# Decoder with eight stages on one core: another order in the masked attention, merged state-scan instructions, and the expert LayerNorm's affine part moved to the next stage

**Trace summary.** How to read it: one execution, slowest core, us unless ns; L and a number is a source line. 1 busy time by engine, 2 the same in 40 slices (tenths; PEclk the granted TensorE clock), 3 DMA queues, 4 the chain that set the end, 5 groups by cost and what they waited for, 6 DMA issues and landing times. The chain is left out here.

```text
span 6403.0 us, 177617 instructions
## 1 busy us (share of the span) xinstructions
PE 5101.1 (80%) x62372; PEld 3029.1 (47%) x62372; DVE 4850.3 (76%) x10259; ACT 3337.4 (52%) x4888; POOL 3342.2 (52%) x3199
## 2 busy tenths in 40 slices
PE   6999999999999985887858866999856657777880
PEld 3444344444444333665655534666645446666440
DVE  5999999999999974997973265677758828888334
ACT  4666666666666653565722212444446627777440
POOL 4444454444445222665615473555546629888443
PEclk9999999999999996998978977999978859999995
DMA  1111111111111122211124531000011022222443
GB/s 49 49 47 46 51 44 50 43 50 44 50 48 43 49 66 64 58 46 40 42 58 119 128 107 33 18 16 17 12 35 35 27 57 73 73 73 72 130 132 106
DMA packets 620501, 368.28 MB, mean 58 GB/s; under 512 B 67337, under 2 KB 601292, under 8 KB 619852
## 3 DMA queue, kind: packets, MB, share of 16 engines
q1 hardware_dynamic: 598652, 333.12, 18.8%
q0 software_dynamic: 11648, 21.26, 1.6%
q10 hardware_dynamic: 9552, 5.58, 0.3%
HBM read 204.83 MB, written 66.85 MB: 42 GB/s over the span
## 5 line engine op out<-in xcount | busy, mean ns | idle before, releaser
L1419 ACT ACTIVATE mb_dA<-ps,mb_a_neg 128x1024 f32<-128x1024 f32 x1008 | 1124.0, 1115 | 809.6 <-PE ps L1177 795.7
L1856 DVE TENSOR_TENSOR mb_m<-mb_dA,ps 128x352 f32<-128x352 f32 x2016 | 950.4, 512 | 0.0
L1865 DVE TENSOR_TENSOR ps<-mb_m,ps 128x352 f32<-128x352 f32 x1984 | 944.7, 521 | 0.0
L1160 PE MATMUL ps<-mb_m,mb_ident 128*32 128x320 f32 x7936 | 741.7, 446 | 8.5 <-DVE mb_m L1849 1.6
L1209 PE MATMUL ps<-mb_m,mb_cz 128*32 128x256 f32 x8064 | 622.7, 380 | 34.4 <-issue 20.6
L1849 DVE TENSOR_TENSOR mb_m<-mb_dA,ps 128x320 f32<-128x320 f32 x1008 | 483.0, 479 | 97.5 <-PE ps L1160 80.5
L1192 PE MATMUL ps<-mb_ur,mb_bl 64*128 64x256 bf16 x4032 | 388.7, 271 | 53.6 <-DVE mb_m L1856 50.6
L1177 PE MATMUL ps<-mb_ur,mb_sel 64*128 64x256 bf16 x4032 | 396.6, 275 | 21.7 <-DMA mb_ur<-mb_pc 12.4
L1209 PEld LDWEIGHTS ps<-mb_m,mb_cz 128*32 128x32 f32 x8064 | 255.3, 110 | 327.5 <-issue 53.3
L1715 POOL TENSOR_TENSOR mb_ys<-mb_ys,mb_cbu 128x256 f32<-128x256 f32 x64 | 47.0, 734 | 535.3 <-ACT mb_ys L1516 534.3
L1177 PEld LDWEIGHTS ps<-mb_ur,mb_sel 64*128 64x128 bf16 x4032 | 114.9, 94 | 383.7 <-issue 236.7
(11 more groups left out here) (507 smaller groups left out, 13264.5 us busy)
## 6 DMA issues: line engine op xcount, KB each, us to landing
mb_ur<-mb_pc SPq DMA_DIRECT2D x768, 64.0 KB
mb_bl<-mb_pc SPq DMA_DIRECT2D x576, 64.0 KB
ef_w<-in_ef_w SPq DMA_DIRECT2D x35, 514.5 KB
mx_w<-in_mx_w SPq DMA_DIRECT2D x39, 384.0 KB
moe_made<-mx_y SPq DMA_DIRECT2D x39, 256.0 KB
ea_wqk<-in_ea_wqk SPq DMA_DIRECT2D x70, 129.0 KB
ea_wvo<-in_ea_wvo SPq DMA_DIRECT2D x70, 128.5 KB
ea_x<-hidden SPq DMA_DIRECT2D x280, 32.0 KB, 2.1
```

Source lines behind the costliest of these rows:

```text
L1160: mm = nc.tensor.matmul(out[c:c + 32], weights[:, c:c + 32], moving, start=start, stop=stop, skip_group_check=not grouped)
L1419: nc.scalar.activation(dA[:, t % RING].rearrange("p (g n) -> p g n", g=2), ps[:, DT:DT + 2, :], ACT.Exp, scale=a_neg[:, 0:1]).then_inc(dA_ ...
L1856: nc.vector.tensor_tensor(m[:, t % RING, cols], dA[:, t % RING, cols], state(u, t - 1, cols), ALU.mult).then_inc(md_ready.sem, 1)
L1865: nc.vector.tensor_tensor(h, m[:, t % RING, cols], h, ALU.add).then_inc(hd_ready.sem, 1)
```

**Timings so far.**

| what | value |
|---|---|
| time, median of 3 runs | 6367.59 us (6364.3 to 6377.52) |
| the profiled execution: its time, its span | 6404.64 us, 6403.0 us |
| busy, share of the span | PE 80%, DVE 76%, ACT 52%, POOL 52% |
| state scan, DVE, mean of one: 320 columns, 352 multiply, 352 add | 479, 512, 521 ns |
| masked attention, DVE idle before the mask product, in all | 42.9 us |
| masked attention, DVE L821 (zeros marked), mean | 2696 ns |
| expert attention, POOL L711 and L714 (affine), mean | 727, 728 ns |
| expert FFN, POOL L3793 and L3795 (affine), mean | 1269, 1270 ns |

**Task.**

```python
x = _layernorm(x + L0_attn(x))            # a selective state scan and a gated MLP
x = _layernorm(x + L0_xattn(x, ctx, pos)) # causal attention with rope
x = _layernorm(x + L0_ffn(x))             # attention, then a sparse mixture of 8 experts
x = _layernorm(x + L1_attn(x))            # grouped-query attention
x = _layernorm(x + L1_xattn(x, ctx, mask))
x = _layernorm(x + L1_ffn(x))             # 4 encoder layers as experts, top 2 per sequence
```

```python
# the state scan of L0_attn, over 64 time steps
h = dA * h + dt_t[..., None] * B_t[:, None, :] * x_t[..., None]
y_t = jnp.einsum('ben,bn->be', h, C_t)

# L1_xattn
score = einsum('bhqd,bhkd->bhqk', q, k) / sqrt(8)
score = score * mask
score = where(score == 0, -1e9, score)
alignment = softmax(score, axis=-1)

# L1_ffn, one expert
x = _layernorm(x + o, n1w, n1b)                 # o: attention of the expert
ff = relu(x @ l1w.T + l1b) @ l2w.T + l2b
return _layernorm(x + ff, n2w, n2b)
```

**Patch.** In the masked attention, TensorE computes the scores of quad j + 2 in period j, behind the value projection, where it computed those of quad j + 1 at the period's beginning. VectorE does the mask product ahead of `finish` of an older quad and marks the zeros behind it, as a function of its own. SyncE asks for a quad's mask rows ahead of a store instead of behind it. In the state scan, VectorE's two pieces of 352 columns become one of 704. In the expert attention, the affine part of the LayerNorm and the load of its rows are gone; the expert FFN applies it twice: ScalarE to the transposed tokens, as scale and bias of the copy from PSUM, and GpSimd to the tokens themselves, for the residual, with two instructions on a chunk. The rows come with the FFN's own weights.

```diff
@@ attention8, sync
                     if plan:
-                        sp.wait_ge(affined.sem, affined.at(i - 4))
+                        sp.wait_ge(scaled.sem, scaled.at(i - 4))
...
-                        sp.dma_start(ln_rows[:, u].rearrange("p a d -> p (a d)"), w["ln"][bass.ds(e, 1)].to_broadcast(
-                            [128, 256])).then_inc(wt_loaded.of(u), 16)
...
-                        sp.wait_ge(finished.sem, finished.at(i))
+                        sp.wait_ge(scaled.sem, scaled.at(i))
                     sp.dma_start(tiles_of(x_out, i, 2), y[:, u]).then_inc(y_stored.of(u), 16)
 
                 def step(k, u):
+                    if mask is not None and live(k + 4):
+                        late(k + 4, u)
                     store(k, u)
-                    if live(k + 4):
+                    if mask is None and live(k + 4):
                         late(k + 4, u)
@@ attention8, tensor
-                    if live(j + 1):
+                    if mask is None and live(j + 1):
                         scores(j + 1, one)
...
                     if live(j):
                         project_v(j, u)
+                    if mask is not None and live(j + 2):
+                        scores(j + 2, (u + 2) % 4)
                     if live(j - 1):
                         values(j - 1, past, 1)
@@ attention8, gpsimd
-                def affine(i, u):
-
-                    pool.wait_ge(scaled.sem, scaled.at(i))
-                    if plan:
-                        pool.wait_ge(wt_loaded.of(u), wt_loaded.at(i, u))
-                    nc.gpsimd.tensor_tensor(y[:, u], y[:, u], row_pair(ln_rows[:, slot(u), 0]), ALU.mult).then_inc(
-                        affined.sem, 1)
-                    pool.wait_ge(affined.sem, affined.at(i, 1))
-                    nc.gpsimd.tensor_tensor(y[:, u], y[:, u], row_pair(ln_rows[:, slot(u), 1]), ALU.add).then_inc(
-                        affined.sem, 1)
-
                 def period(j, u):
                     two = (u + 2) % 4
-                    if tail == "affine" and live(j - 3):
-                        affine(j - 3, (u - 3) % 4)
@@ attention8, vector
+
+                def mark_dead(i, u):
+
                     dve.wait_ge(masked.sem, masked.at(i))
-
                     nc.vector.scalar_tensor_tensor(p[:, u], p[:, u], 0.0, p[:, u], ALU.is_equal, ALU.subtract).then_inc(
                         s_masked.sem, 1)
...
+                    if mask is not None and live(j + 1):
+                        mask_scores(j + 1, one)
                     if mask is not None and live(j - 2):
                         finish(j - 2, two)
                     if mask is not None and live(j + 1):
-                        mask_scores(j + 1, one)
+                        mark_dead(j + 1, one)
@@ mamba
         PE_PART = slice(704, 1024)
-        DVE_PARTS = [slice(0, 352), slice(352, 704)]
+        DVE_PART = slice(0, 704)
...
-                def decay_part(i, u, t, g):
+                def decay_part(i, u, t):
                     if t > 1:
-                        dve.wait_ge(hd_ready.sem, hd_ready.at(i, 2 * (t - 2) + g + 1))
-                    cols = DVE_PARTS[g]
-                    nc.vector.tensor_tensor(m[:, t % RING, cols], dA[:, t % RING, cols], state(u, t - 1, cols),
+                        dve.wait_ge(hd_ready.sem, hd_ready.at(i, t - 1))
+                    nc.vector.tensor_tensor(m[:, t % RING, DVE_PART], dA[:, t % RING, DVE_PART], state(u, t - 1, DVE_PART),
                                             ALU.mult).then_inc(md_ready.sem, 1)
 
-                def add_part(i, u, t, g):
-                    if g == 0:
-                        dve.wait_ge(ub_done.sem, ub_done.at(i, t + 1))
-                    dve.wait_ge(md_ready.sem, md_ready.at(i, 2 * (t - 1) + g + 1))
-                    cols = DVE_PARTS[g]
-                    h = state(u, t, cols)
-                    nc.vector.tensor_tensor(h, m[:, t % RING, cols], h, ALU.add).then_inc(hd_ready.sem, 1)
+                def add_part(i, u, t):
+                    dve.wait_ge(ub_done.sem, ub_done.at(i, t + 1))
+                    dve.wait_ge(md_ready.sem, md_ready.at(i, t))
+                    h = state(u, t, DVE_PART)
+                    nc.vector.tensor_tensor(h, m[:, t % RING, DVE_PART], h, ALU.add).then_inc(hd_ready.sem, 1)
...
                         decay_pe_part(i, u, t)
                         if t >= 2:
-                            add_part(i, u, t - 1, 0)
-                            add_part(i, u, t - 1, 1)
+                            add_part(i, u, t - 1)
...
-                        decay_part(i, u, t, 0)
-                        decay_part(i, u, t, 1)
+                        decay_part(i, u, t)
@@ expert_ffn
-        w = st.sb("w", [128, DEEP, 1029])
-        ln = st.sb("ln", [128, DEEP, 2, 128])
+        w = st.sb("w", [128, DEEP, 1031])
+        ln = st.sb("ln", [128, DEEP, 4, 128])
...
                     sp.dma_start(ln[:, u].rearrange("p a d -> p (a d)"), dram["ef_ln"][bass.ds(e, 1)].to_broadcast(
-                        [128, 256])).then_inc(loaded.of(u), 16)
+                        [128, 512])).then_inc(loaded.of(u), 16)
...
-                    nc.scalar.copy(tT[:, u % 2], ps[:, 6, :]).then_inc(turn_taken.sem, 1)
+                    nc.scalar.activation(tT[:, u % 2], ps[:, 6, :], ACT.Identity, scale=w[:, u, 1029:1030],
+                                         bias=w[:, u, 1030:1031]).then_inc(turn_taken.sem, 1)
...
+                def affine_in(i, u):
+
+                    pool.wait_ge(turn_done.sem, turn_done.at(i))
+                    nc.gpsimd.tensor_tensor(tk[:, u], tk[:, u], row(u, 2), ALU.mult).then_inc(skip_ready.sem, 1)
+                    pool.wait_ge(skip_ready.sem, skip_ready.at(i, 1))
+                    nc.gpsimd.tensor_tensor(tk[:, u], tk[:, u], row(u, 3), ALU.add).then_inc(skip_ready.sem, 1)
+
                 def chunk(i, u):
+                    if not is_last(i):
+                        affine_in(i + 1, (u + 1) % DEEP)
                     pool.wait_ge(mv_ready.sem, mv_ready.at(i))
...
                     dve.wait_ge(back_done.sem, back_done.at(i))
+                    dve.wait_ge(skip_ready.sem, skip_ready.at(i))
```

More of the change, by code:

```diff
@@ L194, in attention8 @@
                           (bo[:, 0], bcast_rows(w["bo"]))]
-        if tail == "affine":
-            ln_rows = st.sb("ln_rows", [128, WS, 2, 128])
         if rope:
@@ L222, in attention8 @@
         wl_loaded = st.slot_signal("wl_loaded", 2, slots=4)
-        wt_loaded = st.slot_signal("wt_loaded", 2, slots=4)
+        wt_loaded = st.slot_signal("wt_loaded", 1, slots=4)
         x_loaded = st.slot_signal("x_loaded", 4 if plan else 1, slots=4)
@@ L263, in attention8 @@
         scaled = st.counter("scaled", 2)
-        affined = st.counter("affined", 2)
-        finished = affined if tail == "affine" else scaled
         S_ps = ps[:, 0:4, :]
@@ L748, in _ @@
                         period(4 * r + u, u)
-                for j in range(HI, LAST + 2):
+                for j in range(HI, LAST + 1):
                     period(j, j % 4)
@@ L1033, in mamba @@
         mp_ready = st.counter("mp_ready", T - 1)
-        md_ready = st.counter("md_ready", 2 * (T - 1))
+        md_ready = st.counter("md_ready", T - 1)
         hp_ready = st.counter("hp_ready", T - 2)
-        hd_ready = st.counter("hd_ready", 2 * (T - 2))
+        hd_ready = st.counter("hd_ready", T - 2)
         y_summed = st.counter("y_summed", T - 1)
@@ L1183, in products @@
                         if t >= 2:
-                            pe.wait_ge(md_ready.sem, md_ready.at(i, 2 * (t - 1)))
+                            pe.wait_ge(md_ready.sem, md_ready.at(i, t - 1))
                         else:
-                            pe.wait_ge(md_ready.sem, md_ready.at(i - 1, 2 * (T - 2 + t)))
+                            pe.wait_ge(md_ready.sem, md_ready.at(i - 1, T - 2 + t))
                         if tl == 0:
@@ L1206, in contract @@
                     pe.wait_ge(mp_ready.sem, mp_ready.at(i, t))
-                    pe.wait_ge(md_ready.sem, md_ready.at(i, 2 * t))
+                    pe.wait_ge(md_ready.sem, md_ready.at(i, t))
                     for pr in range(4):
@@ L1417, in decay @@
                     act.wait_ge(dt_done.sem, dt_done.at(i, t))
-                    act.wait_ge(md_ready.sem, before(md_ready, i, t, 2))
+                    act.wait_ge(md_ready.sem, before(md_ready, i, t))
                     nc.scalar.activation(dA[:, t % RING].rearrange("p (g n) -> p g n", g=2), ps[:, DT:DT + 2, :], ACT.Exp, scale=a_neg[:, 0:1]).then_inc(
@@ L3648, in expert_ffn @@
         shifted = st.counter("shifted")
+        skip_ready = st.counter("skip_ready", 2)
         def w1(u, f):
@@ L3785, in _, with row @@
             def _(pool):
+                def row(u, n):
+                    return ln[:, u, n].rearrange("p (a d) -> p a d", a=1).to_broadcast([128, 4, 128])
+                def affine_in(i, u):
[3 more added lines that the diff above has]
```

(19 more changed lines are left out.)

**Effect.** Faster: a run takes 1.4% less time than it did.

| | kernel before | changed kernel |
|---|---|---|
| time, median | 6368.43 us (4 runs, 6364.3 to 6377.52) | 6279.23 us (4 runs, 6273.89 to 6289.03) |
| ratio | 1 | 0.9855, 95% interval 0.9843 to 0.9868 |
| span of the profiled execution | 6403.0 us | 6280.2 us |
| instructions | 177617 | 172165 |

The account below looks back on a forecast made before the run. Four stages run one after the other, so differences add, with VectorE pacing the scan and the DMA queue the expert attention: 10 + 45 + 35 - 7 = 83 us faster, so 6285 us, range 6230 to 6345.

Parts of the forecast that it names:

- Masked attention, forecast 45 us: Masked attention: mask product first fills VectorE's output-projection wait, mask asked for earlier; 13.3 to 11.9 us a quad, 45 us over 32.
- Expert attention, forecast 35 us: Expert attention: the DMA queue repeats every 9.73 us and loses the LayerNorm rows' 0.51 us issue; 35 us over 70 quads.
- State scan, forecast 10 us: State scan: merged instructions save 0.06 us twice a step, less lost overlap; about 0.01 us a step, 10 us over 1008.
- the new dependence: State scan: multiply directly behind the add it reads runs with a 0.03 us gap instead of about 0.08 us overlap.
- The strongest way to a slower kernel: State scan: dependent add and multiply expose 0.1 us more, 1008 steps lose 100 us, about 6385 us; slower given 0.09.
- Expert FFN, forecast -7 us: Expert FFN: GpSimd gains two 1.27 us instructions a chunk, coming to about TensorE's 7.65 us; 7 us charged as a loss.

**Why the prediction was right, and where its terms were off.**

The kernel is 89.2 us faster, and two stages give most of it. The masked attention became 42.2 us shorter, since VectorE's mask product left the loop that goes through the output projection; that works only with the scores and the mask rows asked for earlier, too. The expert attention became 33.4 us shorter, since SyncE's DMA queue issues one DMA fewer per quad. The scan gave 20.4 us, and the FFN took 2.1 us.

**Masked attention, forecast 45 us, measured 42.2 us.** The prediction filled VectorE's wait for the output projection with the mask product and expected 11.9 us a quad in place of 13.3. The mechanism came: the residual add's wait for the output projection fell from 49.6 to 16.0 us, and a quad takes 11.8 us in the mean where it took 13.1. With VectorE's old order alone put back, that wait was 67.3 us. VectorE is now busy for 11.1 of the 11.8 us, so little is left to fill. The size of the term was right, but no working led to its 11.9 us, so some luck is in it. What the prediction did not see is that the three edits of this stage are no sum; it has no word of the early scores. With any single one of them undone, 31.6 us (VectorE's order), 37.6 us (the early scores) or 61.7 us (the early mask request) of the stage are back, 130.9 us in all where the three together give 42.2. With the product first, it stands where scores and mask must already be there: with late scores it waits 55.4 us for them, with a late request 96.3 us for the DMA, and the stage is then at 464.6 and 488.7 us. The late request is even worse than the kernel before (469.2 us), for the rows are asked for 0.6 us behind the store of an older quad, which itself waits for the end of that quad's way through the pipeline.

A first look at the waits of the kernel before misleads here: VectorE had waited only 3.2 us for the scores, and someone who read that row alone would have left the early scores out.

**Expert attention, forecast 35 us, measured 33.4 us.** The prediction priced the removed DMA issue at 0.51 us, 70 times, and gave GpSimd's two removed instructions nothing. With the DMA alone put back the stage took 730.1 us (the kernel before 730.6 us). With GpSimd's two instructions alone put back, 1.45 us of work a quad, it took 698.7 us against 697.2 us. So all of the gain is the queue's, within the 1.5 us. The Trainium skill, "DMA: Bandwidth & Descriptors", section Issuing engines are not separate DMA queues, says that issuing from several engines only saves the time that a sequencer takes to initiate the DMA, which it calls usually small beside the DMA itself. The trace agrees on the size: 0.52 us from this issue to the next, and 2.7 us (median) from issue to landing for a store of 128 KB in the same round. Small as it is, it counted in full here: nine issues and six look-ups of addresses in a table made a round of 9.73 us, and one issue was worth 33 us.

**State scan, forecast 10 us, measured 20.4 us.** The prediction took a start (0.06 us) off twice a step and charged the new dependence, and spread the rest, 0.01 us, over all 1008 steps. This step failed in where the gain arises, and its size was half of the measured. In the plain steps there was none: 2.123 us before, 2.125 us after. The distances between starts show the terms. Two adds of 352 columns take 0.862 us and one of 704 takes 0.798 us when something independent follows; for the multiplies it is 0.862 and 0.805 us. So the two starts save 0.064 and 0.057 us. When the multiply follows that reads the add's result, the distance is 0.922 us, so the dependence costs 0.124 us, where the prediction had 0.11. With only the adds merged the plain step took 2.192 us, 0.069 us more than before: the dependence is paid, only one start is saved, and the two multiplies start 0.438 us apart instead of 0.431.

The gain came where something else stands between add and multiply or where VectorE waits anyway. In the four steps of a chunk with an output instruction in that place, the step went from 2.321 to 2.192 us: 0.129 us, 63 times, is 8.1 us. The other 12.3 us come from steps in which VectorE waits for other engines. In the typical chunk, seven such steps are together 1.04 us shorter, and in the last three chunks less than 0.3 us; and VectorE's idle time before the first instruction of a step fell from 97.5 to 84.8 us over the stage. Why these waits shrink was not tried and stays open. The strongest way to a slower kernel, a dependence that costs 0.1 us more than estimated, did not come: it cost 0.01 us more.

**Expert FFN, forecast -7 us, measured -2.1 us.** The direction was right. The prediction had GpSimd come to about TensorE's 7.65 us a chunk; its busy time came to 6.25 us. The 2.54 us more a chunk went into a wait for VectorE's statistics (110.9 us before, 7.8 us after), and a chunk takes 7.66 us as before, with TensorE busy for 274 of the stage's 297 us. The 2.1 us lie at the stage's start, where the first statistics come 1.9 us later.

The sum of the forecasts was 83 us; the two errors (10 us in the scan, 5 in the FFN) pull in the same direction, and the masked attention's 3 us and the expert attention's 2 us against it. That makes 93.9 us by the stages of the two traces, 4.7 us more than the 89.2 us between the medians. Single executions spread by more than that, 13 us in the kernel before and 15 us in the changed one, so the rest is not traced to a stage.

**What to carry to other kernels.**

In a software pipeline, price an edit by the loop that it takes work out of, not by the wait rows of one instruction: moving an operation to the head of a period only pays if all that it reads is moved ahead too, and a part of such a change can be slower than none: with two of the three edits, without the early mask rows, the masked attention was 19.5 us longer than with none. Count a DMA queue's issues as the busy time of an engine: where the queue's round equals the stage's period, one issue fewer can be worth more than work on the compute engines. Here one issue of 0.5 us a quad was worth 33 us, and 1.45 us of GpSimd's work a quad was worth 1.5 us. Before merging instructions, see what stands between a producer and its reader: in the scan, two adds and two multiplies of half the length, in an order in which no instruction reads the result of the one right before it, were as fast as one long add and one long multiply that reads its result.

**What the runs showed of the hardware.**

In the scan, a VectorE instruction that waits for nothing starts 0.08 to 0.09 us ahead of the end of the one before it; one that reads the result of the instruction before starts 0.03 us behind its end. The dependent pair costs 0.124 us, twice the 0.057 to 0.064 us of one more start. The Trainium skill, "VectorE: DVE Perf Modes", section Rules for kernel authors, advises to minimise the number of operations and not the semaphores. In this scan the count fell from five to three instructions a step and the plain step stayed at 2.12 us; the measurement decides.

The marking of zeros in the masked attention reads two SBUF operands (L809). It took 2.26 us with GpSimd's normalisation done, and 3.39 us when it began while that still ran. Timeline of both engines in the changed kernel:

```profile
4861.78 2.26 DVE L809 SCALAR_TENSOR_TENSOR x_p<-x_p 128x2048 f32<-128x2048 f32 x1
...
4870.02 3.62 POOL L678 TENSOR_TENSOR x_p<-x_p,x_rec 128x2048 f32<-128x2048 f32 x1
...
4872.40 3.39 DVE L809 SCALAR_TENSOR_TENSOR x_p<-x_p 128x2048 f32<-128x2048 f32 x1
```

GpSimd's instruction ends at 4873.64, 1.24 us behind VectorE's start, and VectorE's is 1.13 us longer. In 18 of the stage's 32 quads the marking starts while a GpSimd instruction of 3.62 us runs, which still has 0.09 to 1.40 us to go; in each of the 18 the marking ends 2.15 to 2.16 us behind GpSimd's end. So it stands still, or nearly so, until GpSimd is done. The Trainium skill, "SBUF — State Buffer", section Who interferes with whom, says that a VectorE instruction with two SBUF inputs contends with a GpSimd instruction that reads SBUF; by these rows, the trace agrees.
